# Decoder layer on eight cores: context scaling and own-row columns placed in other turns, the third norm's columns and the router's shares computed another way

## The edit

Six things are changed together.

1. The scaling of the context stays in turn 8 on VectorE, its magic numbers go to turn 9, and GpSimd's rounding to turn 10. The low halves of two weight pieces (wo2, wo3) stand after a `query_low` in GpSimd's queue.
2. The own rows are normalised in turn 10, and centred (with the bias) in turn 11; TensorE turns both to columns in turn 12 (four transposes), and VectorE copies these in turn 13. ScalarE takes the mean of the rounded context's rows and centres them in turns 12 and 13.
3. The low half of the first chunk's last part goes from turn 15 to turn 17.
4. After the turns, the rows are rounded as columns. The third norm's centred columns are now summed in PSUM, from the own centred columns over the dequantisation scale (an identity matmul) and the centred context times the rounded columns. The rows themselves are still made, for the variance and the residual.
5. The logits are used without the third norm's scale. The shares come from SiLU in place of exp: silu(z-1)/((z-1)-silu(z-1)) is exp(z-1), and the sum divides the result at the very end.
6. The first chunk's gate matmuls stand between the two halves of the logits.

```diff
 CTX_AFTER = 9
...
 WARM_START, WARM_NORMED, WARM_KEY = 3, 2, 1
 BRIDGE_KEY, BRIDGE_QUERY, BRIDGE_TURN, BRIDGE_PROBS, BRIDGE_ROWS, BRIDGE_SCORES = 1, 4, 4, 2, 2, 0
-WARM_ROWS, WARM_ROUND, WARM_CROSS, WARM_THIRD, WARM_ROUTER = 12, 12, 2, 8, 2
+WARM_ROWS, WARM_SCALED, WARM_ROUND, WARM_ROUTER = 12, 6, 1, 1
...
+            units.append(("O", 0, 0))
     return units
 
...
+        ctx_c = sb(top, "ctx_c", [P, CC, C], F32)
...
+        xnt_own, xc_own = picked[:, 0, :], picked[:, 1, :]
         x_own = sb(top, "x_own", [P, C], F32)
         xn_own = sb(top, "xn_own", [P, C], F32)
+        xct_own = xn_own[:].rearrange("p (a n) -> p a n", a=CC)
...
+                def own_spread():
+
+                    unit = ("O", 0, 0)
+                    u = unit_no[unit]
+                    wait(pe, proj_free, u - 1)
+                    pe.wait_ge(own_centred, 1)
+                    for n, src in enumerate((xn_own, xc_own)):
+                        for cc in range(CC):
+                            cols = slice(n * C + cc * P, n * C + (cc + 1) * P)
+                            last = nc.tensor.transpose(proj_ps[:, u % 2, cols], src[:, cc * P:(cc + 1) * P], ident[:])
+                    last.then_inc(proj_full, 1)
...
+                    if turn + 2 == OWN_AFTER:
+                        own_spread()
...
+                keep_warm(WARM_SCALED)
+
+
+                pe.wait_ge(own_scaled, 1)
+                for cc in range(CC):
+                    nc.tensor.matmul(x3_ps[:, cc, :], ident[:], xct_scaled[:, cc, :], start=cc == 0, stop=False,
+                                     skip_group_check=True)
                 keep_warm(WARM_ROUND)
 
 
-                pe.wait_ge(late_loaded, 80)
-                pe.wait_ge(ctx_rounded, 1)
-                pe.wait_ge(xq_ready, 1)
-                for cc in range(CC):
-                    last = nc.tensor.transpose(xqt_ps[:, cc, :], xq[:, cc * P:(cc + 1) * P], ident16[:])
-                last.then_inc(xqt_full, 1)
-                keep_warm(WARM_CROSS)
+                pe.wait_ge(ctx_centred, 1)
                 pe.wait_ge(xqt_done, 1)
                 for cc in range(CC):
-                    last = nc.tensor.matmul(cross_ps, xqt[:, cc, :], ctx_q[:, cc, :], start=cc == 0, stop=cc == CC - 1)
+                    for n in range(CC):
+                        last = nc.tensor.matmul(x3_ps[:, cc, :], ctx_c[:, n, cc * P:(cc + 1) * P], xqt[:, n, :],
+                                                start=False, stop=n == CC - 1, skip_group_check=True)
+                last.then_inc(x3_full, 1)
+
+
+                pe.wait_ge(xqt16_done, 1)
+                for cc in range(CC):
+                    last = nc.tensor.matmul(cross_ps, xqt16[:, cc, :], ctx_q[:, cc, :], start=cc == 0, stop=cc == CC - 1)
                 last.then_inc(cross_full, 1)
-
-                keep_warm(WARM_THIRD)
-                pe.wait_ge(third_ready, 1)
-                for cc in range(CC):
-                    last = nc.tensor.transpose(x3_ps[:, cc, :], xc3[:, cc * P:(cc + 1) * P], ident[:])
-                last.then_inc(x3_full, 1)
+                keep_warm(WARM_ROUTER)
...
-
                 pe.wait_ge(router_low, 1)
                 pe.wait_ge(x3_hi, 1)
                 for cc in range(CC):
                     for n, half in enumerate((router_hi, router_lo)):
                         nc.tensor.matmul(logits_ps, x3t_hi[:, cc, :], half[:, cc, :], start=cc == 0 and n == 0, stop=False)
+                pe.wait_ge(chunk_low[0][GATE], 1)
+                wh, wl = (half[:, part_cols[GATE]].rearrange("p (a n) -> p a n", a=CC)
+                          for half in (high_chunk(0), low_chunk(0)))
+                for cc in range(CC):
+                    for n, w in enumerate((wh, wl)):
+                        nc.tensor.matmul(gate_ps[:, 0, 0:CI], x3t_hi[:, cc, :], w[:, cc, :], start=cc == 0 and n == 0,
+                                         stop=False)
                 pe.wait_ge(x3_lo, 1)
                 for cc in range(CC):
                     last = nc.tensor.matmul(logits_ps, x3t_lo[:, cc, :], router_hi[:, cc, :], start=False,
                                             stop=cc == CC - 1)
                 last.then_inc(logits_full, 1)
+                for cc in range(CC):
+                    last = nc.tensor.matmul(gate_ps[:, 0, 0:CI], x3t_lo[:, cc, :], wh[:, cc, :], start=False,
+                                            stop=cc == CC - 1)
+                last.then_inc(gate_full, 1)
 
                 for c in range(CHUNKS + 2):
                     if c < CHUNKS:
-                        hidden(c, GATE, gate_ps, silu_done, gate_full)
+                        if c:
+                            hidden(c, GATE, gate_ps, silu_done, gate_full)
...
+                def ctx_means():
+
+                    act.wait_ge(ctx_rounded, 1)
+                    for cc in range(CC):
+                        nc.scalar.activation(ctx_c[:, cc, :], ctx_q[:, cc, :], ACT.Identity, scale=-1.0 / C,
+                                             accum_out=minus_ctx_mean[:, cc:cc + 1]).then_inc(ctx_mean, 1)
+
+                def centre_ctx():
+
+                    act.wait_ge(ctx_mean, CC)
+                    for cc in range(CC):
+                        last = nc.scalar.activation(ctx_c[:, cc, :], ctx_q[:, cc, :], ACT.Identity,
+                                                    bias=minus_ctx_mean[:, cc:cc + 1])
+                    last.then_inc(ctx_centred, 1)
...
+                    if turn == 12:
+                        ctx_means()
+                    if turn == 13:
+                        centre_ctx()
...
                     nc.scalar.activation(sil[:, c % 2, :], gate_ps[:, c % 2, 0:CI], ACT.Silu,
-                                         scale=rstd_own[:, 1:2]).then_inc(silu_done, 1)
+                                         scale=third_scale[:, 0:1]).then_inc(silu_done, 1)
...
+                nc.scalar.activation(unused[:], minus_half[:], ACT.Silu)
+                act.wait_ge(own_turned, 1)
+                act.wait_ge(inv_dq_ready, 1)
+                nc.scalar.activation(xct_scaled[:], xct_own, ACT.Identity, scale=inv_dq[:, 0:1]).then_inc(own_scaled, 1)
+                act.wait_ge(xqt_done, 1)
+                nc.scalar.activation(xqt16[:], xqt[:], ACT.Copy).then_inc(xqt16_done, 1)
                 act.wait_ge(x3_full, 1)
                 nc.scalar.activation(x3t_hi[:], x3_ps, ACT.Copy).then_inc(x3_hi, 1)
                 high_of_chunk(5, GATE, UP)
 
                 act.wait_ge(router_top, 1)
-                nc.scalar.activation(share[:], top8[:, 0:TOP_K], ACT.Exp, bias=minus_top[:, 0:1],
-                                     accum_out=share_sum[:, 0:1]).then_inc(router_exp, 1)
+                act.wait_ge(third_scaled, 1)
+                nc.scalar.activation(shift_silu[:], below_top[:], ACT.Silu, bias=minus_one[:, 0:1],
+                                     scale=third_scale[:, 0:1]).then_inc(router_silu, 1)
 
...
+                def own_centre():
+
+                    link(dve, dve_chain, dve_links, nc.vector.bn_stats(stats_own[:, 0, :], x_own[:]))
+                    link(dve, dve_chain, dve_links, nc.vector.bn_aggr(mean_var_own[:, 0, :], stats_own[:, 0, :]))
+                    nc.vector.tensor_scalar(xc_own, x_own[:], mean_var_own[:, 0, 0:1], None,
+                                            ALU.subtract).then_inc(own_centred, 1)
+
+                def own_columns():
+
+                    u = unit_no[("O", 0, 0)]
+                    dve.wait_ge(proj_full, u + 1)
+                    nc.vector.tensor_copy(xnt_own, proj_ps[:, u % 2, 0:C])
+                    nc.vector.tensor_copy(xct_own, proj_ps[:, u % 2, C:2 * C].rearrange("p (a n) -> p a n", a=CC)
+                                          ).then_inc(proj_free, 1)
+                    dve.wait_ge(proj_free, u + 1)
+                    nc.vector.tensor_copy(amax_all[:, 0:1], amax_all[:, 1:2]).then_inc(own_turned, 1)
+
...
-                def ctx_round():
+                def ctx_scaled():
 
                     raw = ctx_raw[:, OWN, :]
                     link(dve, dve_chain, dve_links, nc.vector.tensor_scalar(
                         raw, raw, q_scale[:, 1:2], FP8_MAX, ALU.mult, ALU.min))
                     link(dve, dve_chain, dve_links, nc.vector.tensor_scalar(
                         raw, raw, -FP8_MAX, None, ALU.max))
+
+                def ctx_magic_of():
+
+                    raw = ctx_raw[:, OWN, :]
                     link(dve, dve_chain, dve_links, nc.vector.tensor_scalar(
                         ctx_tmp[:].bitcast(U32), raw.bitcast(U32), EXP_BITS, None, ALU.bitwise_and))
                     nc.vector.tensor_scalar(ctx_tmp[:], ctx_tmp[:], FP8_MIN_NORMAL, ROUND_TO_4_BITS,
                                             ALU.max, ALU.mult).then_inc(ctx_magic, 1)
 
...
+                    if turn == OWN_AFTER - 1:
+                        own_columns()
...
                     pt_half(turn - 2, 2)
+                    if turn == 17:
```

(133 more changed lines are left out.)

## What the kernel has to compute

```python
x = x + attn(layernorm(x))          # 16 heads, 4 key heads, rope, blocks of 128 with the block before
x = x + dequant(quant8(layernorm(x))) @ dequant(quant8(ctx)) + bias   # one scale per tensor, from its amax
h = layernorm(x)
share, chosen = top_k(softmax(h @ router_w.T), 4); share /= sum(share)
x = x + sum over the 32 experts e of share[e] * (silu(h @ gate_w[e].T) * (h @ up_w[e].T)) @ down_w[e].T
```

## Baseline

| | |
|---|---|
| median of 3 runs | 285.84 us (285.42 to 286.29) |
| profiled execution's own time | 284.87 us |
| its span on the slowest core | 283.1 us (all cores 280.9 to 283.1) |
| TensorE busy | 262.6 us, 93% of the span |
| VectorE busy | 241.0 us, 85% |
| ScalarE busy | 216.5 us, 76% |
| GpSimd busy | 191.9 us, 68% |
| chain that ended last, by engine | PE 67%, DVE 14%, ACT 10%, issue 5% |

### One profiled run, no edit

One profiled execution on the slowest core, in us unless ns is written; L12 is line 12 of the kernel. 1 busy time (PEld: TensorE's weight loads), 2 busy tenths in 40 slices (PEclk: granted clock), 3 DMA queues, 4 the chain that ended last, 5 costly groups with the idle time before them and its releaser, 6 DMA issues.

```text
span 283.1 us, 5715 instructions; the slowest of 8 cores (280.9 to 283.1 us)
## 1 busy us (share of the span) xinstructions
PE 262.6 (93%) x1851; PEld 238.8 (84%) x1851; DVE 241.0 (85%) x650; ACT 216.5 (76%) x558; POOL 191.9 (68%) x159
## 2 busy tenths in 40 slices
PE   5587788999998999999979999999999989999996
PEld 2366577888998999899979998999999978779995
DVE  0659979999989899799999997989898685866983
ACT  1377699999999989697869896977978879148631
POOL 0048669856799895668778674669576849509970
PEclk9999999999999999999999999999999999999999
DMA  6876312000020000000008100000059000490000
GB/s 139 275 235 197 96 54 74 2 0 3 1 78 0 0 2 3 0 1 2 0 1 294 41 3 0 2 1 2 0 178 318 9 2 0 137 334 31 1 2 20
DMA packets 4781, 17.99 MB, mean 64 GB/s; under 512 B 912, under 2 KB 1808, under 8 KB 3600
## 3 DMA queue, kind: packets, MB, share of 16 engines
q1 hardware_dynamic: 4752, 17.63, 19.8%
HBM read 17.50 MB, written 0.13 MB: 62 GB/s over the span
## 4 chain that ended last, share of the span: by engine, by line
PE 67%; DVE 14%; ACT 10%; issue 5%; DMA 2%; POOL 0%; DVEq 0%; ACTq 0%; POOLq 0%
PE proj_ps L485 16%; PE acc_ps L485 10%; PE o_ps L485 10%; PE score_ps L485 6%; PE pt_ps L551 5%; PE score_ps L538 3%; PE gate_ps L485 3%; PE up_ps L485 3%; PE gate_ps L704 3%; ACT probs L860 3%; DVE q_rot L1086 2%; DMA x_res<-x_in 2%; PE acc L763 2%; DVE q_rot L1069 2%; ACT swap L819 2%
## 5 line engine op out<-in xcount | busy, mean ns | idle before, releaser
L860 ACT ACTIVATE probs<-probs,row_max 128x128 f32<-128x128 f32 (+1 forms) x128 | 57.2, 450 | 7.7 <-DVE row_max L1105 6.9
L1519 POOL TENSOR_TENSOR probs<-probs,row_inv 128x512 f32<-128x512 f32 (+1 forms) x32 | 47.9, 1499 | 9.0 <-DVE row_inv L1128 9.0
L1492 POOL TENSOR_TENSOR swap<-swap,sin_sb 128x512 f32<-128x512 f32 x32 | 46.2, 1445 | 8.5 <-ACT swap L820 8.4
L485 PE MATMUL proj_ps<-xnt_hi,proj_hi 128*128 128x256 f32 x160 | 47.7, 298 | 3.1 <-DVE q_rot L1069 1.1
L485 PE MATMUL proj_ps<-xnt_hi,proj_lo 128*128 128x256 f32 x160 | 45.2, 283 | 0.0
L485 PE MATMUL proj_ps<-xnt_lo,proj_hi 128*128 128x256 f32 x160 | 45.2, 282 | 0.0
L1086 DVE TENSOR_TENSOR q_rot<-q_rot,swap 128x512 f32<-128x512 f32 x32 | 40.3, 1259 | 0.1
L485 PEld LDWEIGHTS proj_ps<-xnt_hi,proj_hi 128*128 128x128 f32 x160 | 30.6, 192 | 5.5 <-DVE q_rot L1069 1.9
L485 PE MATMUL acc_ps<-out_hi,o_hi 128*128 128x256 f32 x120 | 33.8, 282 | 0.0
L485 PE MATMUL acc_ps<-out_lo,o_hi 128*128 128x256 f32 x120 | 33.5, 280 | 0.0
L485 PE MATMUL acc_ps<-out_hi,o_lo 128*128 128x256 f32 x120 | 33.5, 279 | 0.0
(11 more groups left out here) (252 smaller groups left out, 819.7 us busy)
## 6 DMA issues: line engine op xcount, KB each, us to landing
raw_middle<-expert_in SPq DMA_DIRECT2D x3, 1152.0 KB, 12.6
raw_end<-expert_in SPq DMA_DIRECT2D x3, 1152.0 KB, 12.2
raw_early<-expert_in SPq DMA_DIRECT2D x2, 1152.0 KB, 9.4
stage<-wq_in SPq DMA_DIRECT2D x4, 512.0 KB, 4.7
stage<-wo_in SPq DMA_DIRECT2D x4, 512.0 KB, 4.4
x_res<-x_in SPq DMA_DIRECT2D x4, 256.0 KB, 6.0
ctx_raw<-ctx_in SPq DMA_DIRECT2D x1, 1024.0 KB, 8.8
stage<-wk_in SPq DMA_DIRECT2D x1, 512.0 KB, 7.5
```

Source lines behind the costliest of these rows:

```text
L485: last = nc.tensor.matmul(dst, a, b_, start=start and n == 0, stop=stop and n == 2, skip_group_check=skip)
L860: last = nc.scalar.activation(p, p, ACT.Exp, bias=row_max[:, s % 2, h, blk:blk + 1], scale=-1.0, accum_out=row_sum[:, s % 2, h, blk:blk + 1])
L1492: nc.gpsimd.tensor_tensor(v, v, sin_sb[:].unsqueeze(1).to_broadcast([P, 2, T]), ALU.mult).then_inc(rope_sin, 1)
L1519: nc.gpsimd.tensor_tensor(p, p, inv, ALU.mult).then_inc(prob_norm, 1)
```

## Measured

Run time went down by 0.85%.

The changed kernel takes 283.27 us (median of 4 runs, 283.11 to 283.85), beside 286.04 us for the kernel before (4 runs): a ratio of 0.9915, 95% interval 0.9892 to 0.9938, so 1.8 to 3.1 us less. The forecast was 283.4 us. The kernel before was run again beside the experiments, at 285.37 us (22 runs) and 285.58 us (13 runs); against these the changed kernel, which was not run again, is 2.1 to 2.3 us faster. Six further runs, three of the kernel before, one of E1 and two of E2, took over 5% longer with a lower granted clock on one die and are left out of the medians.

The account below looks back on a forecast made before the run. It took TensorE's stream to bound the turns, except where VectorE's queue holds it up, and one chain through all engines the end. -0.9 - 1.3 + 0.6 + 0.4 - 1.2 = -2.4 us from 285.84 gave 283.4 us, range 281.6 to 285.7.

Parts of the forecast that it names:

- The context's work, spread over turns eight to ten: Turn eight: spreading scaling, magic numbers and rounding over three turns takes back 0.9 of TensorE's 1.42 us gap.
- the way to 286.3 us: Turns nine to thirteen: new VectorE and ScalarE work holds TensorE as much as closed gaps; slower: 0.11.
- The low half of the first expert chunk, moved from turn fifteen to seventeen: Turn fifteen: TensorE's 1.30 us wait behind the 1.81 us low half goes, saving 1.3 us.
- The own rows' pieces: In the turns: four more TensorE transposes add 0.6 us, disturbance by new ScalarE and VectorE pieces 0.4 us.
- Behind the turns: After the last turn: logits about 1.0 us earlier, shares some 0.3 us longer, first hidden columns about 1.2 us earlier.
- the forecast's other side: VectorE and ScalarE hold TensorE up, GpSimd's halves after the shares keep the end in place: 286.3 us; slower: 0.11.
- the first term: Turn eight: spreading the context's work over turns eight, nine and ten saves 0.9 us.

Follow-up runs that it names:

- E1: The kernel before with the context's magic numbers in turn 9, its rounding in turn 10, and the low half in turn 17; 287.10 us beside 285.37 us.
- E2: The kernel before with only the context's magic numbers moved to turn 9 and its rounding to turn 10; 287.27 us beside 285.37 us.

## Review

### Why the time came out as forecast, and what the forecast left out

The main cause of the gain (2.77 us in the first comparison, 2.1 to 2.3 us against the later runs of the kernel before) is the order of VectorE's and GpSimd's work in turns eight to ten, and it is the three orders together: the context's scaling, magic numbers and rounding in turns eight, nine and ten, with the own rows' second norm moved out of turn nine. With these and the low half's move alone, and nothing changed behind the turns, the kernel before fell from 285.58 to 283.71 us. With the norm put back into turn nine, the changed kernel took 286.00 us, no faster than the 285.58 us of the kernel before. The rest of the change alone, with the context's work and the low half left where they were, took 284.52 us beside 285.37, 0.85 us less. The norm's move alone was not timed; in the kernel before TensorE was busy without a gap from 154.70 to 166.30 us, between the row_inv (the reciprocal of the softmax sums, one per attention step) of steps nine and ten, so no wait stood there for it to remove.

- **The context's work, spread over turns eight to ten, forecast at 0.9 us.** It is 1.2 us: counted from the first row_inv, step 9 comes 1.66 us earlier and step 10 1.18 us earlier with the three orders changed and all else up to there as before. But the forecast gave the reason as the spreading of the context's work. That step failed: spread without the norm's move, together with the low half's move, it cost 1.7 us (287.10 us beside 285.37). The norm and the bias took 1.2 us of VectorE in turn nine; the magic numbers behind them then met GpSimd's normalising of the probabilities. The second operation took 2.00 us in place of 0.43 us, ended 0.28 us behind GpSimd's instruction, and TensorE waited 2.0 us for the q_rot behind it. The forecast named VectorE's new load in turns nine to thirteen as the way to 286.3 us; one line's place decides between that and 283.3 us.
- **The low half of the first expert chunk, moved from turn fifteen to seventeen, forecast at 1.3 us.** Mis-sized: 0.4 us. The 1.3 us wait of TensorE in turn fifteen goes, but 0.86 us arrive at the last output product, and a wait of 0.61 us appears a little later behind an o_lo. Another 0.46 us are lost before the rows' maximum: in turn seventeen the low half overlaps GpSimd's queue, GpSimd's rstd_two takes 1.42 us in place of 0.70 us, and its last low half now runs while VectorE makes the variance of the last rows. That operation on two elements a partition took 0.62 us in place of 0.17 us, and ended 0.03 us behind GpSimd's. The 1.81 us of turn fifteen, on which the forecast built this term, were not the low half's own length either. The shortest instruction of this shape on VectorE took 0.95 us, with GpSimd idle; in turn fifteen it ran beside GpSimd's normalising and ended 0.82 us behind it. In turn seventeen it runs beside a low half of GpSimd's, takes 2.03 us and again ends 0.82 us behind that, and VectorE's next low half takes 2.60 us in place of 1.88 us. So the move left one such meeting for others.

The timeline of the kernel before, and then of the changed one, at these places:

```profile
223.57 2.90 POOL L1519 TENSOR_TENSOR probs<-probs,row_inv 128x512 f32<-128x512 f32 x2 [0.79 <-DVE row_inv L1128]
...
234.49 0.70 POOL L1540 TENSOR_TENSOR rstd_two<-var_two,minus_half 128x2 f32<-128x2 f32 x1
...
235.94 1.88 DVE L421 TENSOR_TENSOR low_early<-raw_early,high_early 128x768 fp32r<-128x768 f32 x1
...
241.31 1.85 POOL L421 TENSOR_TENSOR low_middle<-raw_middle,high_rotated 128x768 fp32r<-128x768 f32 x1
...
243.29 0.17 DVE L1198 TENSOR_SCALAR var_two<-mean_var_two 128x2 f32<-128x2 f32 x1
...
274.58 0.95 DVE L421 TENSOR_TENSOR low_end<-raw_end,high_late 128x768 fp32r<-128x768 f32 x1
```

```profile
231.53 1.85 POOL L437 TENSOR_TENSOR low_early<-raw_early,high_early 128x768 fp32r<-128x768 f32 x1 [1.51 <-ACT high_early L976]
...
233.34 1.42 POOL L1646 TENSOR_TENSOR rstd_two<-var_two,minus_half 128x2 f32<-128x2 f32 x1
...
234.78 2.60 DVE L437 TENSOR_TENSOR low_early<-raw_early,high_early 128x768 fp32r<-128x768 f32 x1
...
240.88 1.84 POOL L437 TENSOR_TENSOR low_middle<-raw_middle,high_rotated 128x768 fp32r<-128x768 f32 x1
...
242.13 0.62 DVE L1268 TENSOR_SCALAR var_two<-mean_var_two 128x2 f32<-128x2 f32 x1
```

- **The own rows' pieces (centred and turned to columns within the turns), forecast to cost 1.0 us.** They cost 0.46 us at the end of the turns where the context's work and the low half stay in their old turns: 1.24 us by step 13, of which 0.77 us come back by step 14. Beside the new orders they cost 0.69 us: the rows' maximum is 0.91 us earlier in the changed kernel and 1.60 us with the orders and the low half's move alone. What gives the 0.77 us back was not tested.
- **Behind the turns (the third norm's columns summed another way, shares by SiLU, gate matmuls earlier), forecast at 1.2 us.** 1.1 us, measured twice: between the rows' maximum and the first turn of hidden columns the changed kernel is 1.11 us shorter, and 1.12 us with both moves in the turns undone. Counted from the rows' maximum the logits come 1.0 us earlier, as forecast. From the logits to the shares it is 0.5 us longer, where 0.3 us were forecast. That takes up most of what the early table load gives: the hidden columns' first operation on VectorE began 0.68 us behind the shares, and now begins 0.04 us behind them. The shares, the early table load and the early gate matmuls alone, with the third norm's columns made as before, cost 1.2 us (286.55 us beside 285.37; 0.6 us at the first hidden columns): the gate matmuls then stand in front of the logits, where with the new columns they fill TensorE's wait for x3t_lo.

The terms as measured, -1.2 - 0.4 + 0.7 - 1.1, give -2.0 us, and the changed kernel's traces show -2.0 us at the first hidden turn and at the last instruction. So GpSimd's late low halves did not keep the end in place, as the forecast's other side had it. That the forecast's -2.4 us comes near is in part luck: the low half's gain was put 0.9 us too high, while the context's work gave 0.3 us more and the own rows' pieces cost 0.3 us less than forecast, and the condition on which the first term hangs was missing.

The Trainium skill, on the page "SBUF — State Buffer", section "Who interferes with whom", says that a VectorE instruction in a two-port mode and a GpSimd instruction take a shared pair of SBUF ports as an exclusive lock: the one that comes second waits until the first is done. The traces agree: 2.00 us in place of 0.43, and 0.62 in place of 0.17, ending 0.28 and 0.03 us behind GpSimd's instruction. On "ScalarE: Activation LUTs", section "What ACT_TABLE_LOAD costs", it gives about 1283 ns for the load; here it took 1.28 us.

### What to carry to other kernels

Before a piece of work is moved to a later place in an engine's queue, look at what already stands there and what the neighbouring engine runs at that moment: the piece may be short where it was and several times as long where it goes. Changes of order that look separate can hold each other up or cover for each other, so time them together and undo them one at a time. An instruction's time in a trace need not be its own length: compare it with the shortest of the same shape before you count on taking it away. A wait that goes is not yet time at the end: count marks from a common event on each core and see how much arrives at each.

### What the runs showed of the hardware

- A VectorE instruction that is held up beside GpSimd's shows as a long one and not as idle time: the magic operation took 0.43 us or 2.00 us with the same shape, an operation on 128x2 elements 0.17 or 0.62 us, and a low half on 128x768 0.95 us or 1.81 to 2.60 us. It works in both directions: GpSimd's rstd_two on 128x2 took 0.70 us, and 1.42 us where it began during VectorE's low half of 2.03 us.
- A wait of 2.0 us on TensorE can cost more than itself. In the kernel before with the context's work alone spread, the norm and the magic numbers both in turn nine, TensorE was busy 0.98 of 3 us on the slowest core, and the granted clock in the next two stretches of 3 us was 0.60 and 0.83, that is partly at 1.2 GHz in place of 2.4. Five of its eight cores fell like this and reached attention step 11 about 1.5 us after the three that kept 1.00. In the changed kernel with the norm put back into turn nine, with the same wait (1.01 of 3 us busy on the slowest core), seven of eight cores kept 1.00. What decides between the two was not tested.
